# The last two units of a feed-forward sum added in rows of tokens over the transposed sums of the others

## What was changed

The down sums of steps up to LAST - 2 stay transposed. Step LAST - 2's are made one step earlier, ahead of `gate_up(LAST)`. The transposed sums are copied to SBUF by ScalarE between its work for step LAST - 1 and for step LAST, and transposed into four PSUM tiles, one for each pair of batch items (112 tokens by 256 features). The last two steps' down sums are then made with the hidden values as weights and the down weights as moving data, and accumulate in those four tiles. VectorE adds the residual pair by pair, and three transfers carry away pairs 0 and 1, pair 2, and pair 3.

```diff
-        y_rows = [scores[0:PT, 0:PAIRS * P].rearrange("q (n d) -> q n d", n=PAIRS)] + [
-            scores[0:PT, j * BANK:j * BANK + 2 * P].rearrange("q (n d) -> q n d", n=2) for j in (1, 2)]
+        y_rows = [bank[0:PT, 0:D] for bank in (tail, mb, score_col[2], ob)]
...
         @block.sync
...
-            sp.wait_ge(fin_ready, 3)
-            sp.dma_start(out_v[:, 2:4, :], fin[0:PT, 2:4, :]).then_inc(out_done, 16)
+            sp.wait_ge(fin_ready, 2)
+            sp.dma_start(out_v[:, 0:2, :], fin[0:PT, 0:2, :]).then_inc(out_done, 16)
+            sp.wait_ge(fin_ready, 4)
+            sp.dma_start(out_v[:, 3, :], fin[0:PT, 3, :]).then_inc(out_done, 16)
...
         @block.scalar
...
-            for s in range(10, LAST + 1):
+            for s in range(10, LAST):
                 silu(s)
                 hidden_hi(batch_of(s))
...
-            act.wait_ge(y_done, 1)
-            act.copy(xnT[:, 0, :], y_ps[0]).then_inc(yT_act, 1)
-            act.wait_ge(y_done, 2)
-            for t in (EARLY, LATE):
-                act.copy(xnT[:, 1, t], y_ps[1][:, t]).then_inc(yT_act, 1)
-            act.wait_ge(fin_ready, 2)
-            act.dma_start(out_v[:, 0:2, :], fin[0:PT, 0:2, :]).then_inc(out_done, 16)
+            for k in range(KD):
+                act.wait_ge(*((y_done, 1) if k == 0 else (down_done, LAST - 1)))
+                act.copy(xnT[:, k, :], y_ps[k]).then_inc(yT_act, 1)
+            silu(LAST)
+            hidden_hi(batch_of(LAST))
+
+            act.wait_ge(fin_ready, 3)
+            act.dma_start(out_v[:, 2, :], fin[0:PT, 2, :]).then_inc(out_done, 16)
...
         @block.vector
...
-            dve.wait_ge(y_ps_ready, 1)
-            dve.tensor_tensor(fin[0:PT, :, 0:P], x1[0:PT, :, 0:P], y_rows[0], ALU.add).then_inc(fin_ready, 1)
-            for g in range(2):
-                n = slice(2 * g, 2 * g + 2)
-                dve.wait_ge(y_ps_ready, g + 2)
-                dve.tensor_tensor(fin[0:PT, n, P:D], x1[0:PT, n, P:D], y_rows[g + 1], ALU.add).then_inc(fin_ready, 1)
+            for n in range(PAIRS):
+                dve.wait_ge(y_row_ready, n + 1)
+                dve.tensor_tensor(fin[0:PT, n, :], x1[0:PT, n, :], y_rows[n], ALU.add).then_inc(fin_ready, 1)
...
         @block.tensor
...
-            def last_down():
...
+            def output_rows():
+                for n in range(PAIRS):
+                    for k in range(KD):
+                        if n == 0:
+                            pe.wait_ge(yT_act, k + 1)
+                        mm(y_rows[n][:, k * P:(k + 1) * P], xnT[:, k, n * PT:(n + 1) * PT], ident[:, :], start=k == 0, stop=False,
+                           is_transpose=True, skip_group_check=True)
+
+            def down_rows(s):
+                u, b = STEPS[s][0], batch_of(s)
+                c = slice(u % IC * CCOLS + 2 * KD * P, (u % IC + 1) * CCOLS)
+                hi, lo = whi[u // IC % 2][:, c], wlo[u // IC % 2][:, c]
+                parts = batch_parts(b)
+                for n in range(PAIRS):
+                    if n % (PAIRS // len(parts)) == 0:
+                        p = n * len(parts) // PAIRS
                         pe.wait_ge(hhi_done, b + 1 + p)
                         pe.wait_ge(hlo_done, b + 1 + p)
...
+                    t = slice(n * PT, (n + 1) * PT)
+                    for i, (h, w) in enumerate(((hhi, hi), (hhi, lo), (hlo, hi))):
+                        ins = mm(y_rows[n], h[b % 2][:, t], w, start=False, stop=s == LAST and i == 2, skip_group_check=True)
+                    if s == LAST:
+                        ins.then_inc(y_row_ready, 1)
...
-            for s in range(12, LAST + 1):
+            for s in range(12, LAST):
                 gate_up(s)
                 down(s - 2)
-            down(LAST - 1)
-            last_down()
...
-            pe.wait_ge(yT_act, 1)
-            output_rows(0, range(PAIRS))
-            pe.wait_ge(yT_act, 2)
-            output_rows(1, (0, 1))
-            pe.wait_ge(yT_act, 3)
-            output_rows(1, (2, 3))
+            down(LAST - 2)
+            gate_up(LAST)
+            output_rows()
+            down_rows(LAST - 1)
+            down_rows(LAST)
```

More of the change, by code:

```diff
@@ L216, in build @@
         whi_done, wlo_done, down_done = sem("whi_done"), sem("wlo_done"), sem("down_done")
-        y_done, yT_act, y_ps_ready, fin_ready = sem("y_done"), sem("yT_act"), sem("y_ps_ready"), sem("fin_ready")
+        y_done, yT_act, y_row_ready, fin_ready = sem("y_done"), sem("yT_act"), sem("y_row_ready"), sem("fin_ready")
         out_done = sem("out_done")
@@ L388, in _ @@
                         load_expert(e + TSLOTS - 1, part)
-            sp.wait_ge(fin_ready, 3)
-            sp.dma_start(out_v[:, 2:4, :], fin[0:PT, 2:4, :]).then_inc(out_done, 16)
-            sp.wait_ge(out_done, 2 * 16)
+            sp.wait_ge(fin_ready, 2)
+            sp.dma_start(out_v[:, 0:2, :], fin[0:PT, 0:2, :]).then_inc(out_done, 16)
+            sp.wait_ge(fin_ready, 4)
+            sp.dma_start(out_v[:, 3, :], fin[0:PT, 3, :]).then_inc(out_done, 16)
+            sp.wait_ge(out_done, 3 * 16)
         @block.gpsimd
@@ L570, in _ @@
                     split_hi(s)
-            act.wait_ge(y_done, 1)
-            act.copy(xnT[:, 0, :], y_ps[0]).then_inc(yT_act, 1)
-            act.wait_ge(y_done, 2)
-            for t in (EARLY, LATE):
-                act.copy(xnT[:, 1, t], y_ps[1][:, t]).then_inc(yT_act, 1)
-            act.wait_ge(fin_ready, 2)
-            act.dma_start(out_v[:, 0:2, :], fin[0:PT, 0:2, :]).then_inc(out_done, 16)
-            act.wait_ge(out_done, 2 * 16)
+            for k in range(KD):
[5 more added lines that the diff above has]
+            act.dma_start(out_v[:, 2, :], fin[0:PT, 2, :]).then_inc(out_done, 16)
+            act.wait_ge(out_done, 3 * 16)
         @block.vector
@@ L1001, in down @@
                         for i, (w, h) in enumerate(((hi, hhi), (hi, hlo), (lo, hhi))):
-                            ins = mm(y_ps[m][:, t], w[m], h[b % 2][:, c], start=s == 0 and i == 0, stop=False,
-                                     skip_group_check=True)
+                            ins = mm(y_ps[m][:, t], w[m], h[b % 2][:, c], start=s == 0 and i == 0,
+                                     stop=s == LAST - 2 and i == 2, skip_group_check=True)
+                        if s == LAST - 2 and m == 0:
+                            ins.then_inc(y_done, 1)
@@ L1011, in last_down @@
+            def down_rows(s):
[6 more added lines that the diff above has]
+                        p = n * len(parts) // PAIRS
                         pe.wait_ge(hhi_done, b + 1 + p)
                         pe.wait_ge(hlo_done, b + 1 + p)
-                        for i, (w, h) in enumerate(((hi, hhi), (hi, hlo), (lo, hhi))):
-                            ins = mm(y_ps[m][:, t], w[m], h[b % 2][:, t], start=False, stop=p == 1 and i == 2,
-                                     skip_group_check=True)
@@ L1016, in last_down @@
-                    ins.then_inc(y_done, 1)
+                    t = slice(n * PT, (n + 1) * PT)
[3 more added lines that the diff above has]
+                        ins.then_inc(y_row_ready, 1)
             def weight_rows(e, dst, t):
```

## The computation

```python
x = hidden_states.reshape(-1, h)              # 448 tokens, h = 256
w = _top_p_weights(softmax(x @ router_w.T), 0.9)
out = jnp.zeros_like(x)
for e in range(8):
    g = jax.nn.silu(x @ gate_w[e].T)          # 512 wide
    u = x @ up_w[e].T
    out = out + (g * u @ down_w[e].T) * w[:, e:e + 1]
...
x = x + ffn(_layernorm(x))
```

## The kernel as it stood

| what | value |
|---|---|
| time, median of 3 runs | 205.24 us (205.17 to 205.52) |
| the profiled execution's own time | 205.15 us |
| its span in the profile | 203.3 us |
| TensorE (PE) busy | 196.5 us, 97% |
| VectorE (DVE) busy | 135.4 us, 67% |
| ScalarE (ACT) busy | 91.6 us, 45% |
| chain that ended last, by engine | PE 91%, DVE 3%, POOL 2%, ACT 2%, issue 1% |

### One profiled run, no edit

One profiled execution on the slowest core, in us unless ns is written; L12 is line 12 of the kernel. 1 busy time (PEld: TensorE's weight loads), 2 busy tenths in 40 slices (PEclk: granted clock), 3 DMA queues, 4 the chain that ended last, 5 costly groups with the idle time before them and its releaser, 6 DMA issues.

```text
span 203.3 us, 3382 instructions
## 1 busy us (share of the span) xinstructions
PE 196.5 (97%) x1213; PEld 161.1 (79%) x1213; DVE 135.4 (67%) x310; ACT 91.6 (45%) x190; POOL 5.0 (2%) x16
## 2 busy tenths in 40 slices
PE   7899999999999999999999999999999999999992
PEld 7746746646556768998999999999999999999981
DVE  0675553347548897976867787878787787877542
ACT  2333635305305576575644636354454636353331
POOL 7200000000000000000000000000000000000000
PEclk9999999999999999999999999999999999999998
DMA  4999999999999999400988593691998500000003
GB/s 145 414 409 412 407 403 406 409 407 406 408 415 408 407 416 419 174 0 4 29 225 138 118 230 18 196 155 7 313 42 26 21 5 0 0 0 0 3 0 90
DMA packets 11440, 41.09 MB, mean 202 GB/s; under 512 B 1376, under 2 KB 2592, under 8 KB 11424
## 3 DMA queue, kind: packets, MB, share of 16 engines
q1 hardware_dynamic: 11184, 40.65, 64.9%
q10 hardware_dynamic: 240, 0.23, 0.4%
HBM read 39.03 MB, written 0.46 MB: 194 GB/s over the span
## 4 chain that ended last, share of the span: by engine, by line
PE 91%; DVE 3%; POOL 2%; ACT 2%; issue 1%; DVEq 0%; POOLq 0%
PE scores L966 29%; PE ptb L1002 17%; PE ob L1056 10%; PE scores L1084 10%; PE ob L966 8%; PE ptb L868 3%; PE mb L1044 2%; PE ptb L929 1%; PE scores L868 1%; PE tail L1105 1%; PE ob L1067 1%; PE ptb L895 1%; PE ob L919 1%; PE ptb L1014 1%; PE mb L868 1%
## 5 line engine op out<-in xcount | busy, mean ns | idle before, releaser
L509 ACT CAST hhi<-rows 128x448 fp32r<-128x448 f32 (+1 forms) x33 | 18.2, 554 | 51.1 <-DVE rows L796 44.9
L802 DVE TENSOR_TENSOR hlo<-rows,hhi 128x448 fp32r<-128x448 f32 (+1 forms) x33 | 20.1, 611 | 19.5 <-ACT hhi L509 19.3
L966 PE MATMUL scores<-x2hi,whi 128*128 128x448 f32 (+1 forms) x116 | 30.5, 344 | 0.1
L966 PE MATMUL scores<-x2lo,whi 128*128 128x448 f32 (+1 forms) x116 | 29.9, 338 | 0.0
L966 PE MATMUL scores<-x2hi,wlo 128*128 128x448 f32 (+1 forms) x116 | 29.7, 337 | 0.0
L681 DVE TENSOR_TENSOR wlo<-ring,whi 128x768 fp32r<-128x768 f32 x28 | 26.8, 957 | 2.6
L1002 PE MATMUL ptb<-hhi,wlo 128*128 128x448 f32 (+1 forms) x70 | 24.0, 343 | 0.0
L1002 PE MATMUL ptb<-hlo,whi 128*128 128x448 f32 (+1 forms) x70 | 23.9, 342 | 0.0
L1002 PE MATMUL ptb<-hhi,whi 128*128 128x448 f32 (+1 forms) x70 | 23.9, 342 | 0.0
L429 ACT CAST whi<-ring 128x768 fp32r<-128x768 f32 x28 | 23.3, 832 | 0.0
L966 PEld LDWEIGHTS scores<-x2hi,whi 128*128 128x128 f32 x116 | 20.3, 188 | 2.3 <-issue 0.9
(11 more groups left out here) (194 smaller groups left out, 258.0 us busy)
## 6 DMA issues: line engine op xcount, KB each, us to landing
rows<-ctx_n SPq DMA_DIRECT2D x24, 512.0 KB, 12.9
ring<-ctx_t SPq DMA_DIRECT2D x24, 500.0 KB, 9.1
ring<-wffn SPq DMA_DIRECT2D x14, 768.0 KB, 8.9
rows<-w32T SPq DMA_DIRECT2D x6, 224.0 KB, 11.3
first<-wffn SPq DMA_DIRECT2D x1, 768.0 KB, 16.2
first<-wffn SPq DMA_DIRECT2D x2, 384.0 KB, 15.8
x<-xp SPq DMA_DIRECT2D x1, 512.0 KB, 5.3
wkv<-wproj SPq DMA_DIRECT2D x1, 512.0 KB, 10.4
```

Source lines behind the costliest of these rows:

```text
L509: act.copy(hhi[b % 2][:, t], hid[b % 2][:, t]).then_inc(hhi_done, 1)
L802: dve.tensor_tensor(hlo[b % 2][:, t], hid[b % 2][:, t], hhi[b % 2][:, t].bitcast(F32), ALU.subtract).then_inc(hlo_done, 1)
L966: ins = mm(dst, w[k], xx[:, k, t], start=n == 0, stop=n == 3 * KD - 1)
```

## A guess before measuring

TensorE was taken to bound the kernel, followed by a tail of copy, transposes, additions and output transfer. With 0.4 us saved from compute and 0.3 us from the last transfer, it forecast 204.55 us, between 204.1 and 205.1 us.

## Measured

Change in run time: -0.48%.

The changed kernel takes 204.43 us (median of 6 runs, 204.11 to 204.52) against 205.28 us of the kernel before (6 runs, 205.14 to 205.52): 0.85 us less, ratio 0.9952, 95% interval 0.9941 to 0.9962. The profiled execution took 204.11 us, with a span of 202.3 us.

The account below looks back on a forecast made before the run.

Parts of the forecast that it names:

- TensorE's program: End of TensorE's work: eight transposes, then two units of row sums without gaps, ending at about 197.9 and 199.3 us.
- Eight transposes: On TensorE ahead of the last two units' sums: about 0.9 us, from four in 0.62 us less overlapped drain.
- a unit of twelve 256-column matmuls: Row sums with 112-column weights on TensorE: about 1.45 us a unit, 0.25 us more than the transposed form.
- The hidden halves of the last unit: Inputs to TensorE's last sums: first half near 197.65 us, before TensorE wants it; second readable about 196.8, now 198.0 us.
- The way to a slower kernel: TensorE's 24 accumulating matmuls start 0.16 us apart instead of 0.12, adding 1.0 us: 205.7 us; chance of slower 0.07.
- The last addition: Additions by pairs keep pace with TensorE; only the last stays behind, ending at 199.75 instead of 200.16 us: 0.4 us less.
- The last transfer's size: Final output transfer carries 112 KB, half of before, with two others already under way: estimated 0.3 us less.

## Review

### Why the predicted time held, and which step of it did not

The forecast was 204.55 us, 0.7 us less than before: 0.4 us because the last addition ends earlier, and 0.3 us because the last transfer is half as large. Measured were 204.43 us, 0.85 us less. The parts on the compute engines came out; the step from the last addition to the end came out in size, but not for the reason given.

**The main cause of the measured gain.** The 448 KB of output leave as one stream, which the end waits for. It begins 0.9 us after the first transfer is issued, and from that issue to the end of the span the profiled executions show 3.43 us before and 3.35 us after. The change moved the first issue from 199.87 to 198.95 us. Of these 0.92 us, 0.16 us were there before the change acts (the same piece of the chain of waits starts at 190.76 and 190.60 us), which leaves 0.76 us; with the 0.08 us by which issue to end is shorter the sum is 0.84 us, where the times differ by 0.85 us. The 0.76 us have two parts, too: the first addition starts 0.51 us earlier, since copies and transposes are done before TensorE's last two units (198.81 to 198.14 us, less 0.16 us), and the first transfer is issued 0.81 instead of 1.06 us after it, since the first addition no longer spans all pairs. TensorE's granted clock has no part in it: it is 1.00 in both profiled executions up to the end of TensorE's work.

**TensorE's program: as forecast.** Eight transposes were put at 0.9 us and took 0.88 us; a unit of twelve 256-column matmuls was put at 1.45 us, from six of that shape in the output projection, and took 1.41 us against 1.20 us in the transposed form. The hidden halves of the last unit, which come one unit later, were to be ready when TensorE wants them, and were: the chain of waits goes from one unit's row sums to the next without a wait. The way to a slower kernel, matmuls 0.16 us apart instead of 0.12, did not happen; they start 0.12 us apart. Its price was also added up too high: 24 times 0.04 us are 1.0 us, which on the forecast gives 205.5 us and not the 205.7 us named for it.

**The last addition: right, but not what sets the end.** Its end moved from 200.16 to 199.62 us, which is 0.38 us without the 0.16 us, and 0.4 us was forecast. But with the first transfer held for one more addition (three pairs in one transfer), and every addition and the last transfer left in place, the kernel took 204.92 us. With a separate transfer for each pair, the first one issued 0.36 us earlier against the additions and the last one not moved, it took 204.19 us, which the intervals do not quite part from the changed kernel's time. The end follows the first issue, as long as the rest comes close behind it. That the sum came out near is luck: the last addition gained half of what the first issue did, and the 0.3 us put on the last transfer's size stood in for the other half.

**The last transfer's size: the step that failed.** The forecast took 0.3 us from its being 112 KB instead of 224 KB, with two others already under way. It did land in 2.3 instead of 2.7 us, but its size alone does not set that: in the kernel with the first transfer held, the same 112 KB, issued at the same place, took 2.8 us. A late transfer's time to land depends on the bytes ahead of it. What the third transfer does bring is that pair 2 joins the stream one addition earlier: with pair 2's transfer alone held for one addition, so that pairs 2 and 3 left together 0.71 us after the first issue, the kernel took 204.90 us, although no transfer was larger than in the changed kernel. With only two transfers of 224 KB it took 204.89 us, and 204.88 us with their queues swapped. In the five traces where the next transfer follows within 0.36 us, issue to end of span is 3.35 to 3.50 us; in the three where the second half follows 0.70 us after, it is 3.8 to 4.0 us.

**Which part of the change is needed.** Additions by pairs and three transfers on the old order of sums took 205.23 us, 0.9991 (0.9981 to 1.0000) of the kernel before: the first issue came at 199.70 instead of 199.87 us, and the last one at 200.36 instead of 200.19 us, later than before and without costing time. The new order of TensorE's work, with the row sums that it needs, carries nearly all of the gain by the medians, and more than half of it by that interval, but it is paid out through the transfers: with the transfers of before behind it, half of it is lost.

**What stays open.** Why the stream thins out when its second half is issued 0.70 us after the first, and not when it is issued 0.32 us after it as in the kernel before, is not settled. By the traces' packet records (448 packets of 1 KB each time) four fifths of the packets have started 1.3 to 1.4 us after the first one in all eight traces; the last one ends after 1.75 to 1.91 us in the five with close transfers, and after 2.20 to 2.31 us in the three others. So it is only the last fifth that spreads. In the full stream about 16 packets are under way at a time, in the thin end 9 and fewer, and single packets are not slower there (50 to 80 ns in the full stream, 46 to 76 ns in the thin end). What spreads it so was not tried.

### What to carry to other kernels

Where the output leaves at the very end, look at the first transfer's issue and at whether the DMA engines then work without a pause; the last addition and the last transfer's size tell less. Order the last sums so that a part of the output is complete while TensorE still works on the rest, and issue each part when it is done. A step that only re-lays data (copy, transpose) can go ahead of the last sums if these can be made in the final layout, even if they cost some more there: here 0.2 us a unit.

### What the runs showed of the hardware

- Of 224 KB issued alone the DMA engines carry about 250 GB/s; with a second transfer's packets among them, 280 to 360 GB/s in the kernel before and the changed one.
- Four transfers of 112 KB in place of one of 224 and two of 112 KB cost nothing that shows: 204.19 against 204.43 us.
- When the second 224 KB are issued 0.70 us after the first, the stream ends at 190 GB/s and less for more than half a microsecond, on either queue and in one piece or two (three kernels, 204.88 to 204.90 us).
- Split matmuls can go on adding to a PSUM tile that transposes have written, at their usual pace: three of them in 0.35 us.
